# Softmax denominators of a decoder block: reciprocals by logarithm and exponential on ScalarE, and an earlier product for them

### What does this kernel compute?

```python
def attn(x, Wq, Wk, Wv, Wo):              # b=2, l=512, D=128; H=16 heads, 4 of keys, HD=64
    q, k, v = heads(x @ Wq), repeat(heads(x @ Wk)), repeat(heads(x @ Wv))
    q, k = rope(q), rope(k)
    a = q @ k.T / sqrt(64) + slopes * (j - i)     # ALiBi
    a = softmax(a)
    return (a @ v).reshape(b, l, 1024) @ Wo

x = x + attn(layernorm(x), ...)
x = x + cross_attention(layernorm(x), ctx, mask, ...)   # 8 heads, 32 keys
x = x + msa_and_moe(layernorm(x), ...)                  # 16 heads of 8, then 8 experts, argmax gate
```

### What was edited?

The plan puts the denominators' product directly behind the pair's last output products and everything that follows it one or more slots earlier. ScalarE's copy of the denominators becomes their logarithm, a second ScalarE instruction makes exp(-log d) of it, for 512 columns at once, and VectorE's reciprocals of the first seven pairs go. The last pair keeps its small reciprocal of 128x8. ScalarE loads at the start a table set that holds both functions, and that of Gelu ahead of its first use.

```diff
     for p in range(PAIRS - 2):
         v = 2 * p + 2
         put(v + 1, 0, ("pv", p, 0), ("pv", p, 1))
-        put(v + 1, 2, ("pv", p, 2), ("pv", p, 3))
+        put(v + 1, 2, ("pv", p, 2), ("pv", p, 3), ("den", p))
         put(v + 1, 3, ("pvout", p))
-        put(v + 2, 0, ("den", p))
-        put(v + 2, 2, ("denout", p))
-        put(v + 2, 3, ("rc", p, 0))
-        if v + 4 < H:
-            for c in range(1, QT):
-                put(v + 3, c - 1, ("rc", p, c))
-            put(v + 3, 3, ("norm", p))
-            put(v + 4, 1, ("wo", p))
-            put(v + 4, 3, ("res", p))
-        else:
-            put(v + 3, 0, ("rc", p, 1), ("rc", p, 2), ("rc", p, 3), ("norm", p))
-            put(v + 3, 2, ("wo", p))
-            put(H, 0, ("res", p))
+        put(v + 2, 0, ("denout", p))
+        put(v + 2, 1, ("rc", p))
+        put(v + 2, 2, ("norm", p))
+        put(v + 3, 0, ("wo", p))
+        put(v + 3, 1, ("res", p))
...
-    put(H - 1, 2, *[("rc", p, c) for c in range(QT)], ("norm", p))
+    put(H - 1, 2, ("denout", p), ("rc", p), ("norm", p))
...
-                    if p < PAIRS - 2:
-                        dve.wait_ge(a_dens, p + 1)
-                        nc.vector.reciprocal(rden[:, cols], dsb[:, cols]).then_inc(a_rc, 1)
-                    else:
-                        dve.wait_ge(a_den, 1)
-                        nc.vector.reciprocal(rden[:, cols], den_bank(p)[:, cols]).then_inc(a_rc, 1)
...
+            nc.scalar.preload_act_table_set("natural_log_exp_and_others")
...
                     if p >= 1:
-                        act.wait_ge(a_rc, QT * p)
-                    nc.scalar.copy(dsb[:], den_bank(p)[:]).then_inc(a_dens, 1)
+                        act.wait_ge(a_rc, p)
+                    nc.scalar.activation(dsb[:], den_bank(p)[:], ACT.Ln).then_inc(a_dens, 1)
+                elif kind == "rc":
+                    p = e[1]
+                    act.wait_ge(a_dens, p + 1)
+                    if p >= 1:
+                        act.wait_ge(a_norm, p)
+                    nc.scalar.activation(rden[:], dsb[:], ACT.Exp, scale=-1.0).then_inc(a_rc, 1)
...
+            nc.scalar.preload_act_table(ACT.Gelu_apprx_tanh)
             nc.scalar.activation(warm[:], ones[:, 0:1], ACT.Gelu_apprx_tanh)
```

More of the change, by code:

```diff
@@ L138, in attention_plan @@
     put(H - 1, 1, ("pv", p, 2), ("pv", p, 3), ("pvout", p), ("den", p))
-    put(H - 1, 2, *[("rc", p, c) for c in range(QT)], ("norm", p))
+    put(H - 1, 2, ("denout", p), ("rc", p), ("norm", p))
     put(H, 0, *[("pv", p + 1, t) for t in range(QT - 1)], ("wo", p), ("pv", p + 1, QT - 1), ("den", p + 1), ("wo", p + 1, 0), ("wo", p + 1, 1))
-    put(H, 1, ("pvout", p + 1), ("res", p), ("rc", p + 1), ("res", p + 1, 0), ("res", p + 1, 1))
+    put(H, 1, ("pvout", p + 1), ("res", p), ("rclast", p + 1), ("res", p + 1, 0), ("res", p + 1, 1))
     for v in range(H + 1):
@@ L322, in decoder_kernel @@
         a_out, a_outs, a_den, a_dens = sem("a_out"), sem("a_outs"), sem("a_den"), sem("a_dens")
-        a_rc, a_norm, a_last, a_lastres = sem("a_rc"), sem("a_norm"), sem("a_last"), sem("a_lastres")
+        a_rc, a_rclast, a_norm, a_last, a_lastres = sem("a_rc"), sem("a_rclast"), sem("a_norm"), sem("a_last"), sem("a_lastres")
         p_blk, p_done = sem("p_blk"), sem("p_done")
@@ L597, in attention @@
                         if p == PAIRS - 1:
-                            pe.wait_ge(a_rc, QT * p)
+                            pe.wait_ge(a_dens, p)
                     if p == PAIRS - 1:
@@ L682, in cross @@
                         pe.wait_ge(a_outs, PAIRS)
-                        pe.wait_ge(a_rc, QT * (PAIRS - 1) + 1)
+                        pe.wait_ge(a_rclast, 1)
                         for signal in (x_max, x_exp, x_sum):
@@ L944, in attention @@
                     nc.vector.tensor_reduce(mneg[:, n % 2, t:t + 1], MAXB[t % 2][:], AX.X, ALU.max, negate=True).then_inc(a_mx, 1)
[L945 to L953, removed]
-                    if p < PAIRS - 2:
-                        dve.wait_ge(a_dens, p + 1)
-                        nc.vector.reciprocal(rden[:, cols], dsb[:, cols]).then_inc(a_rc, 1)
-                    else:
-                        dve.wait_ge(a_den, 1)
-                        nc.vector.reciprocal(rden[:, cols], den_bank(p)[:, cols]).then_inc(a_rc, 1)
+                elif kind == "rclast":
+                    dve.wait_ge(a_den, 2)
+                    nc.vector.reciprocal(rlast[:].rearrange("p t j -> p (t j)"), ROWB[:, 0:2 * QT]).then_inc(a_rclast, 1)
                 elif kind == "norm":
                     p = e[1]
-                    dve.wait_ge(a_rc, QT * p + QT)
+                    dve.wait_ge(a_rc, p + 1)
                     dve.wait_ge(a_outs, p + 1)
@@ L974, in attention @@
                         if e[2] == 0:
-                            dve.wait_ge(a_rc, QT * p + 1)
+                            dve.wait_ge(a_rclast, 1)
                         dve.wait_ge(a_last, e[2] + 1)
@@ L1226, in attention @@
                     p = e[1]
-                    act.wait_ge(a_misc[turn(("den", p))[0]], turn(("den", p))[1] + 1)
+                    if p < PAIRS - 2:
+                        act.wait_ge(a_misc[turn(("den", p))[0]], turn(("den", p))[1] + 1)
+                    else:
+                        act.wait_ge(a_den, 1)
                     if p >= 1:
-                        act.wait_ge(a_rc, QT * p)
-                    nc.scalar.copy(dsb[:], den_bank(p)[:]).then_inc(a_dens, 1)
+                        act.wait_ge(a_rc, p)
[6 more added lines that the diff above has]
+                    nc.scalar.activation(rden[:], dsb[:], ACT.Exp, scale=-1.0).then_inc(a_rc, 1)
             for e in PLAN:
```

### What does the profiler show before the change?

One profiled execution on the slowest core, in us unless ns is written; L12 is line 12 of the kernel. 1 busy time (PEld: TensorE's weight loads), 2 busy tenths in 40 slices (PEclk: granted clock), 3 DMA queues, 4 the chain that ended last, 5 costly groups with the idle time before them and its releaser, 6 DMA issues. The chain is left out here.

```text
span 209.6 us, 3378 instructions; the slowest of 8 cores (200.7 to 209.6 us)
## 1 busy us (share of the span) xinstructions
PE 190.2 (91%) x1229; PEld 127.1 (61%) x1229; DVE 148.0 (71%) x268; ACT 108.9 (52%) x196; POOL 104.6 (50%) x87
## 2 busy tenths in 40 slices
PE   7658879999999989999999999998898889987994
PEld 7535649774464645655456453575796446566993
DVE  1667855477789997997988978829666887126324
ACT  2259583568797658457545254353222847850020
POOL 7312847166955976597587757652603691001000
PEclk9999975599999999999999999999999999999999
DMA  3994254244332666373684100000000000000000
GB/s 68 229 235 116 46 129 91 61 126 94 63 102 98 154 190 175 93 168 101 151 168 123 40 0 7 0 0 0 3 3 0 0 0 0 3 3 0 0 3 14
DMA packets 10957, 14.97 MB, mean 71 GB/s; under 512 B 4187, under 2 KB 5467, under 8 KB 10908
## 3 DMA queue, kind: packets, MB, share of 16 engines
q1 hardware_dynamic: 10940, 14.75, 29.2%
HBM read 8.36 MB, written 0.07 MB: 40 GB/s over the span
## 5 line engine op out<-in xcount | busy, mean ns | idle before, releaser
L1220 ACT ACTIVATE probs<-bank 128x512 f32<-128x512 f32 x64 | 37.5, 600 | 33.1 <-PE bank L578 32.5
L944 DVE TENSOR_REDUCE mneg<-bank 128x1 fp32r<-128x512 f32 x64 | 42.2, 673 | 13.8 <-PE bank L546 13.3
L1345 POOL TENSOR_TENSOR psums<-psums,probs 128x512 f32<-128x512 f32 x32 | 44.9, 1402 | 9.7 <-ACT probs L1220 7.9
L546 PE MATMUL bank<-khaux,qaux 96*128 96x512 f32 x64 | 29.8, 473 | 4.4 <-DVE mneg L944 2.5
L585 PE MATMUL bank<-probs,vst 128*64 128x512 f32 x128 | 31.0, 605 | 0.0
L577 PE MATMUL bank<-qaux,khaux 97*128 97x512 f32 x64 | 29.9, 467 | 1.0 <-ACT probs L1220 0.8
L1345 POOL TENSOR_TENSOR psums<-probs 128x512 f32<-128x512 f32 x16 | 20.4, 1276 | 15.8 <-ACT probs L1220 15.8
L639 PE MATMUL bank<-onesb 128*128 128x128 bf16 x354 | 25.2, 228 | 2.6 <-DVE onesb L853 1.1
L578 PE MATMUL bank<-qfull,klohi 128*128 128x512 f32 x64 | 26.9, 421 | 0.0
L546 PEld LDWEIGHTS bank<-khaux,qaux 96*128 96x128 f32 x64 | 19.7, 311 | 11.3 <-DVE mneg L944 5.5
L639 PEld LDWEIGHTS bank<-onesb 128*128 128x128 bf16 x354 | 22.4, 104 | 4.8 <-DVE onesb L853 1.1
(11 more groups left out here) (198 smaller groups left out, 295.5 us busy)
## 6 DMA issues: line engine op xcount, KB each, us to landing
qfull<-qhi SPq DMA_DIRECT2D x16, 128.0 KB, 2.4
qfull<-qlo SPq DMA_DIRECT2D x16, 128.0 KB, 2.4
warena<-in_w SPq DMA_DIRECT2D x4, 512.0 KB, 3.9
w2s<-in_w SPq DMA_DIRECT2D x4, 512.0 KB, 4.9
qaux<-qhi SPq DMA_DIRECT2D x15, 128.0 KB, 2.4
cossin<-in_cos_sin SPq DMA_DIRECT2D x1, 512.0 KB, 8.4
warena<-in_rest_w SPq DMA_DIRECT2D x1, 512.0 KB, 10.2
prepw<-in_prep_w SPq DMA_DIRECT2D x1, 512.0 KB, 13.8
```

Of the source, the lines that this page charges most:

```text
L546: nc.tensor.matmul(MAXB[t % 2][:], qaux[0:MROW, u].rearrange("k (q t) -> k t q", t=QT)[:, t], khaux[0:MROW, g], start=True, stop=True).the ...
L944: nc.vector.tensor_reduce(mneg[:, n % 2, t:t + 1], MAXB[t % 2][:], AX.X, ALU.max, negate=True).then_inc(a_mx, 1)
L1220: nc.scalar.activation(probs[:, n % 4, t], STB[t % 2][:], ACT.Exp, scale=HD ** -0.5).then_inc(a_exp, 1)
L1345: ins = nc.gpsimd.tensor_tensor(sums, probs[:, n % 4, 0] if t == 1 else sums, probs[:, n % 4, t], ALU.add)
```

### What were the times without the change?

| what | value |
|---|---|
| median of 3 runs | 207.0 us (206.12 to 207.77) |
| profiled execution, its span on the slowest core (core 3) | 209.6 us |
| spans of the eight cores | 200.7 to 209.6 us |
| busy: PE, DVE, ACT, POOL | 190.2, 148.0, 108.9, 104.6 us |
| reciprocals of 128 columns (L956, L959) | 24 of 0.934 us, 4 of 0.910 us |
| exponentials of the loop (L1220) | 64 of 0.600 us |
| 86.0 to 99.5 us, one pair of heads: PE, DVE, ACT busy | 13.40, 12.24, 8.37 of 13.5 us |
| projection's weight load (L616), idle before it | 1.7 us, of it 1.3 for onorm of DVE; 0.81 at 136.59 us |

### Did it help?

New time over old: 1.043, so slower.

The changed kernel takes 215.5 us (median of 6 runs, 214.2 to 216.3), the kernel before 206.4 us (6 runs, 205.2 to 207.8): a ratio of 1.043, 95% interval 1.040 to 1.046. It is 9 us slower. The prediction was 208.2 us, at most 211.0.

What follows compares the result with a forecast made beforehand. TensorE was taken to set the attention loop's pace, with VectorE delaying it only in short stretches; 1.5 + 1.0 - 0.6 - 0.7, about +1.2 us, gave 208.2 us, range 204.3 to 211.0.

Steps and rivals of the forecast that it cites:

- this path: Attention loop's dense part: longer VectorE stall less grouping, net about +0.5 us for each of three pairs, +1.5 in all.
- The reciprocals lay in VectorE's spare time: Attention loop: reciprocals mostly lie under output products, so taking 28 (25.6 us busy) off VectorE doesn't shorten time by that much.
- The rival: Dense part: VectorE keeps ahead, 0.8 us stalls vanish over five pairs, end gives 0.8; about 202.5 us; faster by over 1%: 0.19.
- the stall grows from 0.8 to about 1.6 us: Dense part of an even head: two products move out, normalisation moves in, so TensorE's stall becomes about 1.6 us, not 0.8.
- Grouping the products saves 0.3 us a pair: Denominators' product and projection, placed next to the output products, save some 0.3 us of changeover a pair.
- each of three pairs costs 0.5 us: Three pairs of the loop: longer stall less grouping gives net about +0.5 us each, +1.5 in all.
- The first pair costs 0.4 us of ScalarE's time: First and last pairs: logarithm and exponential delay awaited exponentials, about +0.4 us each, some +1 in all, less 0.3 grouping each.
- At the end 0.7 us is won: Kernel's end: last but one projection's 0.8 us operand wait goes, with 0.1 left to waits for exponentials.
- The table of functions is loaded once as before: ScalarE's function table: loaded once as before; no time for it in the sum.

### Why was the prediction wrong?

The main cause: the new plan took the projection out of the dense stretch of an even head, five steps of a score and a transposed score product whose pace VectorE sets, so that its time, hidden before, was added to the kernel. With the projection and its addition alone put back there, the loop of a fully clocked core took 103.6 us in place of 108.6 (102.5 before the change), so 5.0 of the 6.1 us that it had grown by were gone, and the kernel's ratio to the one before fell from 1.043 to 1.011 (interval 1.000 to 1.021). On top of it, a stop that the plan made in head 4 let TensorE's clock fall on most cores: filling that stop with idle products took the kernel from 215.5 to 213.5 us. The prediction had this path at 1.5 us, and the clock at nothing.

- *The reciprocals lay in VectorE's spare time, so that removing them shortens nothing.* Right. With the new arithmetic in the old plan the ratio to the kernel before was 1.003, interval 0.998 to 1.008, and the dense stretch took 6.30 us as before. The rival, in which VectorE without reciprocals keeps ahead and the stalls vanish, fails with it: the stall in the changed kernel is 1.7 us. (Its own terms, five stalls and the end at 0.8 us each, give 202.2 us, not 202.5.)
- *In the dense stretch of three middle pairs the stall grows from 0.8 to about 1.6 us, as two products move out and the normalisation moves in.* That VectorE holds the stretch is right, and the size came out: 5.27 us for 3.55 us of steps, a stall of 1.7. It was unchanged at 5.26 us with ScalarE's passes cut short, and at 5.27 us with the projection inside. But one part of the working is wrong: the normalisation had stood in the stretch before and now stands behind the maximum that ends it. Its slot of 1.05 us there is why the stretch became 1.03 us shorter. The size was in part luck. That VectorE sets the length is read from its passes without a gap; no run made these passes shorter.
- *Grouping the products saves 0.3 us a pair, so each of three pairs costs 0.5 us.* This step failed. Beside the output products the projection took 1.09 us to the next product, 0.88 where it had stood; and behind a score product that came late it started 0.6 us after it. The saving went there, and the three pairs cost 0.55, 0.95 and 0.97 us, 2.5 in all, not 1.5. I should have taken the sum by lengths: 1.9 us of products moved out, 1.03 us of stretch regained, 0.9 us lost. The loss is the projection's: with it back in the stretch and the rest of the new plan kept, heads 6 to 13 took 50.9 us, 1.2 less than the 52.1 before the change.
- *The first pair costs 0.4 us of ScalarE's time, less 0.3 for grouping.* The largest error in the loop: heads 2 to 5 grew by 2.7 us. Of these, 0.9 went with the projection put back, and 1.1 with ScalarE's two passes cut to 64 columns. These two need not add up. What remains begins in head 3, where the denominators' product now stands ahead of a transposed score that ScalarE waits for (idle 1.37 us in place of 0.52); this is read from the traces and was not tested alone. I placed the two passes in an average step and didn't read ScalarE's queue in head 4. (The sum was loose here too: 0.4 us for each of two pairs is 0.8, and it has 1.0.) In head 4 stand two copies of keys, four copies that swap halves of a query projection, and the exponentials; with the logarithm and the exponential of the denominators among them, TensorE waits 1.34 us for one exponential, and 0.40 us before that for a maximum, behind VectorE's own work on the keys. ScalarE in that head (core 6 of the changed kernel):

```profile
49.47 0.62 ACT L1185 CAST klohi<-qk 64x512 fp32r<-64x512 f32 x1
50.10 0.62 ACT L1186 CAST khaux<-qk 64x512 fp32r<-64x512 f32 x1
50.63 0.59 ACT L1214 ACTIVATE dsb<-bank 128x512 f32<-128x512 f32 x1
51.12 0.58 ACT L1201 ACTIVATE probs<-bank 128x512 f32<-128x512 f32 x1
51.72 1.16 ACT L1164 COPY rope_s<-bank 32x512 f32<-32x512 f32 x2
52.90 0.63 ACT L1220 ACTIVATE rden<-dsb 128x512 f32<-128x512 f32 x1
53.43 0.58 ACT L1201 ACTIVATE probs<-bank 128x512 f32<-128x512 f32 x1
```

- *At the end 0.7 us is won, as the projection of the last pair but one no longer waits 0.8 us for its operand.* It wasn't, and this term was no cost to begin with. In both kernels that projection starts 2.7 us after the start of the twelve output products ahead of it (124.96 to 127.68 before, 130.51 to 133.24 after), right at their end; the 0.81 us was idle time of the weight loads alone. From head 12 to that projection the changed kernel takes 0.2 us more (25.15 against 24.92); with ScalarE's passes cut to 64 columns it takes 0.3 us less than that.
- *The clock wasn't in the sum at all.* It was worth 2 to 3 us. The slowest core sets the time, and in the profiled execution six of eight cores fell to half clock for some microseconds in and behind head 4, where none did before (on core 3 of the kernel before it had fallen earlier, 0.50 over 30 to 40 us). With 22 small products in TensorE's waits, all eight kept 1.00 over 54 to 68 us, the loop of a fully clocked core stayed at 108.5 us, and the kernel gained 2.1 us (ratio 1.030 in place of 1.043).
- *The table of functions is loaded once as before.* Right: one load of 1.28 us at the start and one before Gelu, as before. The Trainium skill, "ScalarE: Activation LUTs", Table sets: the hidden batching unit, says that this set has exponential and logarithm both; the trace agrees, as seven pairs of them brought no load between.

Putting back the projection and moving the first pair's exponential out of ScalarE's full head brought the kernel to 208.6 us, a ratio of 1.010 to the one before. In heads 3 and 4 some 1.1 us remain (13.6 us against 12.5), 1.3 more in head 3 and 0.2 less in head 4; what the denominators' product costs there by itself was not tried.

### What carries over to other kernels?

Before moving work of the busiest engine, ask who sets the length of the stretch it leaves. Where another engine does, the work was free there and is paid for where it goes; here 0.8 to 1.1 us of projection a pair. And a stop of about a microsecond in a dense stream of products can cost twice: once as a wait, and again as clock on some cores, of which the slowest sets the time. Here it helped to fill such a stop with products that nothing needs.

### What did the hardware show that was not expected?

- How short a stop goes before a fall of the clock: TensorE stood 0.57 us and then, 1.4 us of products later, 1.5 us (counted from where the next product was due), and six of eight cores fell to half clock behind it. With the second stop at 1.0 us and the projection elsewhere six still fell, for a shorter time (0.88 over 14 us, where three had 0.76). With the recorded wait at 0.87 in place of 1.34 us and the projection right behind it, one fell. With both stops filled by products of 0.07 to 0.09 us each, none did. So the length of the stop alone doesn't tell which cores fall.
- What a fall costs: heads 4 and 5 of the changed kernel took 17.2 us on core 5 (clock 0.69 over 58 to 66 us) and 14.4 us on core 6, at full clock.
- VectorE's addition of the rotary parts took 1.18 us in the stretch shown, where the rotary products of the same size took 0.68; in the kernel before it was one of these, the sine product, that took 1.16 us, and the addition 0.68. What ran beside it was not varied, so the cause is open.
